# Edge layers on units of two buckets; the attention layer sums scaled rows by fp32 products

## The diff under test

Both edge layers run on 13 units of two buckets (one unit of one bucket) instead of 25 buckets: one VectorE or ScalarE instruction covers both buckets where it can, gathered rows have two slots of two PSUM banks, and a wait covers a unit. In the attention layer VectorE scales into SBUF as fp32, and one fp32 product per bucket adds the scaled rows; the split and its casts and subtractions are gone there. The logits hold the log-weight of both branches of the leaky relu, with the bound subtracted, so that a sum of three parts and a maximum replace four VectorE steps; the one-hot of the targets is made in bf16 for the logits, and ScalarE casts it to fp32r for the gathering. In layer 0 the columns of the degree are left out (256 of 260), and the units are of three sorts: 8 in 13 are scaled by VectorE, cast by ScalarE and subtracted by GpSimd; 2 are made as before; 3 are scaled by ScalarE and added as fp32.

```diff
@@ edge_layer
-        SLOTS = 4 if kind == 1 else 5
-        message = [sb(f"message{i}", [128, FX]) for i in range(10)] if kind == 1 else None
+        message = sb("message", [128, 10, FX])
-        edge_rows = [... nc.psum_tensor(f"edge_rows_{kind}_{i}", [128, 512], F32)) for i in range(SLOTS)]
+        edge_rows = [... nc.psum_tensor(f"edge_rows_{kind}_{i}", [128, 2, 512], F32)) for i in range(2)]
+            hot_targets = [rows[1, h] for h in range(2)]
+            parts = edge_logits[:, 0:13 * 24].rearrange("p (i s c) -> p i s c", s=3, c=8)
-        own = (3, 11, 15, 22) if kind == 1 else tuple(range(TILES))
+        WHOLE = [(2, 7, 12), (0, 4, 9)] if kind == 0 else [tuple(range(PER))] * 2
+        READ = [(4, 10), (2, 7)] if kind == 0 else [(), ()]
+        POOLED = [tuple(u for u in range(PER) if u not in WHOLE[s] + READ[s]) for s in range(2)]
+        by_vector = {0: POOLED, 1: [tuple(range(PER))] * 2}[kind]
+        fin_at = {0: {4: (0,), 5: (1,), 8: (2, 3, 4), 11: (5,)},
+                  1: {4: (0, 1), 5: (2, 3), 8: (4, 5, 6), 11: (7,)}}[kind]
+        root_at = 8
+        wide = F if kind == 0 else FX
+        BACK = 4
@@ gpsimd
+            def second_part(t, slot, u):
+                p = place(slot, u)
+                wait_of(pool, firsts, POOLED, t, slot, u)
+                pool.tensor_tensor(second[:, p, 0:wide], message[:, p, 0:wide], first[:, p, 0:wide].bitcast(F32),
+                                   ALU.subtract).then_inc(seconds, 1)
@@ vector
+            def scale_rows(t, slot, u):
...
+                vec.wait_ge(gathered, number(t, u))
+                vec.wait_ge(summed, number(t, freed(slot, u)))
+                rows_of = edge_rows[(PER * slot + u) % 2][:, 0:n, 0:wide]
                 if kind == 1:
+                    vec.tensor_tensor(
+                        message[:, p, :].rearrange("p n (h e) -> p n h e", e=HX),
+                        rows_of.rearrange("p n (h e) -> p n h e", e=HX),
+                        scale[half][:, b:b + n, :].rearrange("p n (h o) -> p n h o", o=1)
+                        .to_broadcast([128, n, HEADS, HX]), ALU.mult).then_inc(scaled, 1)
...
+            def second_read(t, slot, u):
...
+                wait_of(vec, firsts_read, READ, t, slot, u)
+                for k in range(n):
+                    last = vec.scalar_tensor_tensor(
+                        second[:, p.start + k, 0:wide], edge_rows[(PER * slot + u) % 2][:, k, 0:wide],
+                        scale[half][:, b + k, :], first[:, p.start + k, 0:wide].bitcast(F32), ALU.mult, ALU.subtract)
+                last.then_inc(seconds_read, 1)
@@ scalar
+            def cast_targets(t, slot, half, piece):
+                n = UNITS[slot].sizes[half]
+                edges = slice(*((0, 7 * RANKS) if piece == 0 else (7 * RANKS, n * RANKS)))
+                act.wait_ge(targets_hot, CREDIT + 2 * t + half + 1)
+                act.wait_ge(gathered, number(t, half_before(slot, half)))
+                act.copy(from_target[half][:, edges], hot_targets[half][:, edges]).then_inc(cast, 1)
@@ tensor
@@ gather_logits
-                    pe.matmul(parts[:, b, :, 0:8], from_source[half][:, edges],
-                              m["logit"][:, at(t), :, 0:8].rearrange("p o s c -> p (o s) c"), start=True, stop=True)
-                    last = pe.matmul(parts[:, b, :, 8:12], from_target[half][:, edges],
-                                     m["logit_r"][:, i + b, :, :], start=True, stop=True)
+                    pe.matmul(parts[:, b, :, :], from_source[half][:, edges],
+                              m["logit"][:, at(t), :, 0:8].rearrange("p o s c -> p (o s) c"), start=True, stop=False)
+                    last = pe.matmul(parts[:, b, :, :], hot_targets[half][:, edges],
+                                     m["logit"][:, i + b, :, 8:16], start=False, stop=True)
@@ add
-                for n, message_part in enumerate((first, second)):
-                    last = pe.matmul(sums[slot][:, 0:FX], to_nodes[:, i, :], message_part[spot(slot, i)][:, :],
-                                     start=i == 0 and n == 0, stop=i == TILES - 1 and n == 1)
+                if u in POOLED[slot]:
+                    wait_of(pe, seconds, POOLED, t, slot, u)
+                    pieces = (first, second)
+                elif u in READ[slot]:
+                    wait_of(pe, seconds_read, READ, t, slot, u)
+                    pieces = (first, second)
+                else:
+                    wait_of(pe, scaled if kind == 1 else whole, by_vector if kind == 1 else WHOLE, t, slot, u)
+                    pieces = (message,)
+                for k in range(n):
+                    hot = to_nodes[:, i + k, :]
+                    if len(pieces) == 1:
+                        hot = hot.bitcast(F32)
+                    for j, piece in enumerate(pieces):
+                        last = pe.matmul(out, hot, piece[:, p.start + k, 0:wide], start=i + k == 0 and j == 0,
+                                         stop=i + k == TILES - 1 and j == len(pieces) - 1)
@@ tile
+                for u, half, v, nxt in steps(t, slot, more):
+                    gather(t, slot, u)
+                    if u >= BACK:
+                        add(t, slot, u - BACK)
+                    elif last is not None:
+                        add(last, 1 - slot, PER + u - BACK)
+                    if nxt and v == 1:
+                        turn_sources(*nxt, 0)
+                    if nxt and kind == 1 and v == 2:
+                        gather_logits(*nxt)
+                    if nxt and v == 4:
+                        turn_sources(*nxt, 1)
```

More of the change, by code:

```diff
@@ L627, in _ @@
             vec.wait_ge(step, n.now())
-            vec.scalar_tensor_tensor(logits, logits, 0.2, logits, ALU.mult, ALU.max).then_inc(step, n.one())
+            vec.scalar_tensor_tensor(best[:, :, :], best[:, :, :], 0.2, best[:, :, :], ALU.mult, ALU.max
+                                     ).then_inc(step, n.one())
             vec.tensor_reduce(flag[:, 1:2], small[:, :], AX.X, ALU.max).then_inc(step, n.one())
+            vec.wait_ge(step, n.now())
+            vec.tensor_tensor(cat[:, :, 0:4], m["hl"][:, :, :], best[:, :, :], ALU.subtract).then_inc(step, n.one())
+            vec.scalar_tensor_tensor(cat[:, :, 4:8], m["hl"][:, :, :], 0.2, best[:, :, :], ALU.mult, ALU.subtract
+                                     ).then_inc(step, n.one())
             vec.wait_ge(step, n.now())
@@ L1141, in _, with __init__, of @@
             pool.nop()
+class Unit:
+    def __init__(self, slot):
+        self.buckets = ([(2 * u, 2) for u in range(12)] + [(24, 1)]) if slot == 0 else (
+            [(0, 1)] + [(2 * u - 1, 2) for u in range(1, 13)])
+        self.half = [0] * (6 + slot) + [1] * (7 - slot)
+        self.sizes = [12 + slot, 13 - slot]
+        self.starts = [0, 12 + slot]
+        self.first_of = [0, 6 + slot]
+        self.last_of = [5 + slot, 12]
+    def of(self, bucket):
+        return next(u for u, (i, n) in enumerate(self.buckets) if i <= bucket < i + n)
+UNITS = [Unit(0), Unit(1)]
+PER = 13
+AHEAD = 26
 def edge_layer(nc, m, d, kind):
@@ L1164, in edge_layer, with part @@
         summed = sem("summed")
+        if kind == 0:
+            whole = sem("whole")
+            firsts_read = sem("firsts_read")
+            seconds_read = sem("seconds_read")
         if kind == 1:
-            seconds_pool = sem("seconds_pool")
+            cast = sem("cast")
             logits_done = sem("logits_done")
             logits_read = sem("logits_read")
-            step = sem("step")
             exponent = sem("exponent")
         room = 13 * 128 // 2
[L1172 to L1178, removed]
+        def part(n):
+            return m["arena"][0:P, n * room:(n + 1) * room].bitcast(BF16)
+        rows = {(k, h): part(2 * k + h) for k in range(2) for h in range(2)}
+        from_source = [part(4 + h) for h in range(2)]
         from_target = [sb(f"from_target{h}", [P, 13 * RANKS], F32R) for h in range(2)]
@@ L1213, in number @@
[L1213 to L1228, removed]
+        turns = [(0, 6), (6, 7)]
@@ new lines, in edge_layer, with number, wait_of, place @@
+        BACK = 4
+        def number(t, u):
+            return PER * t + (AHEAD + u + 1)
+        def wait_of(eng, of, among, t, slot, u):
+            s, base = (slot, 0) if u >= 0 else (1 - slot, -1)
+            u = u if u >= 0 else u + PER
+            each = len(among[0])
+            eng.wait_ge(of, each * t + (AHEAD + each * base + sum(1 for k in among[s] if k <= u)))
+        def place(slot, u):
+            i, n = UNITS[slot].buckets[u]
+            at_ = (5 * slot + i) % 10
+            return slice(at_, at_ + n)
@@ new lines, in freed, with half_before, following, steps @@
+        def freed(slot, u):
+            i, n = UNITS[slot].buckets[u]
+            last = i + n - 1 - 10
+            return UNITS[slot].of(last) if last >= 0 else UNITS[1 - slot].of(last + TILES) - PER
+        def half_before(slot, half):
```

(233 more changed lines are left out.)

181 lines of the change are left out of this document (72 added, 109 removed).

## What the kernel has to compute

```python
x = _layernorm(x + _L0_gnn_ref(...), axis=-1)   # edge layer, kind 0
x = _layernorm(x + _L1_gnn_ref(...), axis=-1)   # edge layer, kind 1 (attention)
# kind 0
h = x @ kernel
agg = segment_sum(edge_vals[:, None] * h[edge_col], edge_row, N); out = relu(agg + bias)
# kind 1: 4 heads of 64
h = (x @ W).reshape(n, 4, 64); hl = sum(a_l * h, -1); hr = sum(a_r * h, -1)
e = leaky_relu(hl[row] + hr[col], 0.2)
ee = exp(e - segment_max(e, row)[row]); att = ee / segment_sum(ee, row)[row]
out = segment_sum(att[:, :, None] * h[col], row)
```

## The kernel as it stood

| what | value |
|---|---|
| time, median of 3 runs | 1966.28 us (1964.71 to 1967.46) |
| profiled execution: time, span | 1964.21 us, 1962.4 us |
| mean granted clock of TensorE, as a share | 0.917 |
| busy in the span: TensorE, VectorE, ScalarE, GpSimd | 1530.0, 1479.4, 973.9, 615.9 us |
| stretch 380 to 600 us, layer 0: gathering products | 739, two for each bucket |
| stretch 800 to 1200 us, attention layer: gathering products | 876, two for each bucket |
| project, L522: fp32 products of 256 columns | 200 products in 400 records, mean 0.411 us a record |
| scaling of one bucket in the attention layer, L1325 | 0.421 us |

### One profiled run, no edit

How to read it: one execution, slowest core, us unless ns; L and a number is a source line. 1 busy time by engine, 2 the same in 40 slices (tenths; PEclk the granted TensorE clock), 3 DMA queues, 4 the chain that set the end, 5 groups by cost and what they waited for, 6 DMA issues and landing times. The chain is left out here.

```text
span 1962.4 us, 47471 instructions
## 1 busy us (share of the span) xinstructions
PE 1530.0 (78%) x12367; PEld 1392.3 (71%) x12367; DVE 1479.4 (75%) x3471; ACT 973.9 (50%) x2175; POOL 615.9 (31%) x851
## 2 busy tenths in 40 slices
PE   0099779999999847898889988886999979999100
PEld 0045459999999837888888888875999979998000
DVE  3299729999999886888888888874666567776355
ACT  0022258988888734555555555544444444444000
POOL 0200020000000114777777777774000000002284
PEclk9999989999999977999998999998999989999555
DMA  3100003333233002222211222200000000001322
GB/s 107 14 0 0 7 28 112 109 107 107 108 104 108 35 0 93 73 68 71 71 68 68 73 69 71 72 22 0 1 0 0 0 1 0 0 0 28 49 61 65
DMA packets 63476, 96.68 MB, mean 49 GB/s; under 512 B 25879, under 2 KB 37678, under 8 KB 63428
## 3 DMA queue, kind: packets, MB, share of 16 engines
q1 hardware_dynamic: 55028, 92.31, 14.6%
q0 software_dynamic: 4800, 3.59, 0.9%
q10 hardware_dynamic: 3600, 0.23, 0.1%
HBM read 89.25 MB, written 6.82 MB: 49 GB/s over the span
## 5 line engine op out<-in xcount | busy, mean ns | idle before, releaser
L1465 PE MATMUL edge_rows<-hs,from_target 125*128 125x260 f32 x2500 | 558.1, 306 | 28.2 <-DVE message L1325 27.4
L1271 POOL TENSOR_TENSOR second<-message,first 128x260 fp32r<-128x260 f32 x525 | 411.8, 796 | 185.9 <-ACT first L1403 181.8
L1465 PEld LDWEIGHTS edge_rows<-hs,from_target 125*128 125x128 f32 x2500 | 402.8, 199 | 46.2 <-DVE message L1325 33.0
L1477 PE MATMUL sums<-first,to_nodes 128*125 128x260 f32 x1250 | 371.0, 297 | 23.0 <-DVE second L1336 20.8
L1084 PE MATMUL sums<-hs,kept 125*125 125x260 f32 x2500 | 385.1, 295 | 0.8 <-ACT kept L1110 0.8
L1477 PE MATMUL sums<-second,to_nodes 128*125 128x260 f32 x1250 | 361.7, 289 | 0.0
L1403 ACT CAST first<-message 128x260 fp32r<-128x260 f32 x625 | 246.6, 409 | 225.0 <-DVE message L1325 217.8
L1084 PEld LDWEIGHTS sums<-hs,kept 125*125 125x125 f32 x2500 | 321.0, 187 | 1.2 <-issue 1.1
L1325 DVE TENSOR_TENSOR message<-edge_rows,scale 128x260 f32<-128x260 f32 x625 | 254.3, 421 | 71.6 <-PE edge_rows L1465 67.1
L1110 ACT CAST kept<-dense 125x500 fp32r<-125x500 f32 (+1 forms) x350 | 186.1, 532 | 230.5 <-PE dense L1073 230.5
L1033 DVE TENSOR_TENSOR arena<-ids,node_pairs 128x1000 bf16<-128x1000 bf16 (+1 forms) x300 | 215.4, 761 | 90.6 <-PE dense L1073 85.3
(11 more groups left out here) (172 smaller groups left out, 1902.2 us busy)
## 6 DMA issues: line engine op xcount, KB each, us to landing
arena<-rows_dram SPq DMA_DIRECT2D x100, 406.2 KB
arena<-rows_dram SPq DMA_DIRECT2D x100, 375.0 KB
targets_dram<-hx SPq DMA_DIRECT2D x25, 127.0 KB
x_sb<-in_x SPq DMA_DIRECT2D x1, 3125.0 KB
out_dram<-x_sb SPq DMA_DIRECT2D x5, 625.0 KB
w_sb<-in_w SPq DMA_DIRECT2D x4, 256.0 KB
dst_w<-in_dst ACTq DMA_DIRECT2D x25, 9.0 KB, 1.7
src_w<-in_src SPq DMA_DIRECT2D x25, 9.0 KB, 1.7
```

Source lines behind the costliest of these rows:

```text
L1271: pool.tensor_tensor(second[spot(slot, i)][:, :], message[spot(slot, i)][:, :], first[spot(slot, i)][:, :].bitcast(F32), ALU.subtract).the ...
L1465: last = pe.matmul(edge_rows[i % SLOTS][:, 0:FX], from_target[half][:, b * RANKS:(b + 1) * RANKS], m["hs"][:, part, i, :], start=part == 0 ...
L1477: last = pe.matmul(sums[slot][:, 0:FX], to_nodes[:, i, :], message_part[spot(slot, i)][:, :], start=i == 0 and n == 0, stop=i == TILES - 1 ...
```

## Expected

TensorE was to bound the attention layer: 0.245 + 0.46 + 0.055 + 0.105 = 0.865 us a bucket, 0.875 with waits, against 0.914, so 25 us less. With nothing for layer 0: 1941 us, 8 times in 10 between 1915 and 1968.

## Measured

New time over old: 1.0126, so slower.

After the change the kernel takes 1991.66 us (median of 4 runs, 1990.65 to 1992.58) against 1966.87 us before, measured beside it: 1.0126 times as long, interval 1.0109 to 1.0144. It is 25 us slower. The two edge layers moved in opposite directions.

What follows compares the result with a forecast made beforehand.

Steps and rivals of the forecast that it cites:

- a layer of TensorE alone: Attention layer: VectorE, ScalarE and GpSimd lose work and none is near the limit; TensorE gets more, without gaps.
- this layer's gain: Attention layer: 0.875 us a bucket against 0.914, 0.04 us in 625 buckets, 25 us less.
- that of the logits: Attention layer, TensorE: logits take 0.105 us a bucket, the target half loading bf16 (0.10 us) instead of fp32r (0.20 us).
- The fp32 product: Attention layer, TensorE: one fp32 product a bucket costs up to 0.48 us, taken as 0.46 us.
- A hundredth put down for waits: Attention layer: waits raise the sum of 0.865 us a bucket to 0.875 us.
- The rival named beside the forecast: Attention layer: clock stays at 0.93, 0.935 us a bucket, 13 us more, 1979 us; slower in all had chance 0.17.
- The step that failed: Layer 0: TensorE's dearer products fill slack, VectorE's shorter work meets waits and GpSimd's disturbance; change counted as nothing.
- the two causes: Layer 0: VectorE waits for ScalarE in two units it subtracts itself, and GpSimd disturbs VectorE; counted as nothing.
- the slack: Layer 0: TensorE's room against VectorE's 0.596 us a bucket, filled by fp32 products costing 0.04 us more on average.

## Review

### Why the prediction was wrong

The forecast was 1941 us, faster; measured were 1991.66 us, slower.

- Right in mechanism: the attention layer becomes a layer of TensorE alone. It is busy 50.0 us of 50 in the changed layer, VectorE 34, ScalarE 17.
- Undersized: this layer's gain. The forecast had 0.875 us a bucket and hence 25 us. Measured were 0.800 us a bucket, without waits, and a layer of 505.1 us in place of 568.9, 64 us less. The term most off is that of the logits, taken at 0.105 us a bucket. In the changed kernel the 26 logit products of 13 buckets start in the 0.66 us before the next gathering, 0.05 us a bucket:

```profile
1008.50 0.18 PE L1547 MATMUL edge_logits<-logit,arena 125*128 x1
...
1009.16 0.73 PE L1578 MATMUL edge_rows<-hs,from_target 125*128 125x260 f32 x4
```

- The fp32 product was taken at 0.46 us, slightly too dear: in the changed kernel's last sums 18 records last 4.11 us with 0.38 us for one, so they start 0.22 us apart, and a product of two records costs 0.44 us. A hundredth put down for waits was not needed. With 0.24 for gathering and 0.05 each for turns and logits, 0.02 of the 0.800 us stay unassigned.
- The Trainium skill ("FP8 and Floating Point Precision", section "TensorE Precision Notes") counts four passes through the array for true fp32. If an fp32r product, which starts 0.12 us after the one before it here, is taken for one pass, four make an estimate of 0.48 us; the trace has 0.44.
- The rival named beside the forecast, a clock that stays at 0.93 in the attention layer, did not happen: from 900 us to the end of the layer the profile shows 1.00.
- The step that failed is the one that put the change in layer 0 at nothing ("I count nothing there"). Layer 0 lost 95 us: 471.1 us against 375.6, 0.749 us a bucket against 0.596. With layer 0 put back and the attention layer left as changed the kernel took 1898.2 us, 93 us less than with the whole change. That is more than the 51 us by which the forecast missed; the larger gain of the attention layer hid the rest.
- The forecast had seen the two causes, "waits for ScalarE in the two units that it subtracts itself" and "GpSimd disturbs it", but it compared only sums of work: VectorE's got shorter and TensorE's was taken to fit into the slack, so nothing was put down. What bounds layer 0 after the change is no engine's work but waits, above all for PSUM slots. Before, five slots of one bucket stood against the way gather, ScalarE, VectorE; after, two slots of two buckets.
- The slack did not hold all of the dearer products either. With those two units and GpSimd's subtraction out of the way TensorE was busy 294.6 us of 300 and a bucket took 0.611 us, not the 0.596 of before: 0.015 us, some 9 us in all.

The main cause: in layer 0 TensorE stands still for slots and one-hots that hang on ScalarE and then VectorE. Its waits rose from 0.039 to 0.166 us a bucket, 0.127 of the 0.153 us that a bucket lost. Of 66.6 us of waits in 300, 28.6 were for slots that VectorE frees after ScalarE, 20.5 for turns behind late one-hots, 12.5 for slots that ScalarE frees alone. When the two units a tile that both engines read from PSUM went the way of the other eight (scaled by VectorE, cast by ScalarE, subtracted by GpSimd), with more work for VectorE and GpSimd, the kernel took 1943.2 us instead of 1991.7: 48 us, half the loss, and the waits fell to 0.080 us a bucket. That few slots are enough to cause such waits was shown on the old layer 0: two slots instead of five with the same work cost 185 us (2083.0 against 1898.2 us). Those two slots hold one bucket each, where the changed layer's hold two; no run gave the changed layer more slots, so how much of its loss more slots alone would return is not shown.

The second cause is GpSimd beside VectorE. With GpSimd's subtraction cut to 8 columns the kernel took 1966.4 us, 25 us less, and a one-hot of 896 columns on VectorE took 0.68 us instead of 1.04. TensorE itself waited only 0.7 us in the whole layer for GpSimd's result, so its effect is read as the disturbance of VectorE; no run separated the two. In the changed kernel the one-hots that run beside a subtraction are the long ones: of 640 columns, 1.01 us beside one and 0.54 us without. The Trainium skill ("SBUF — State Buffer", section "Who interferes with whom") says that VectorE's copies and scalar operations in their two-port modes share a pair of ports with GpSimd, one blocking the other for a whole instruction. The trace agrees as far as these 1.01 and 0.54 us go; which ports the one-hots take is not seen in it.

With both removed, the two units on the other way and GpSimd at 8 columns, the kernel took 1912.8 us. The 15 us that still part it from the 1898.2 us with the old layer 0 lie within what the fp32 products of a fifth of the buckets can cost: 0.44 - 0.24 = 0.20 us, times 125 buckets, 25 us. The 0.026 us a bucket that the waits do not account for make 16 us. This share was worked out and not run by itself.

### What to carry to other kernels

When one engine frees a buffer only after another has read it, compare the time from the filling to the release, with whatever both engines do in between, with the number of buffers times the pace of the filler; sums of work per engine did not show it here. Larger units halve the instructions, but with the same PSUM they also leave fewer slots, and each is held longer. In this layer 0 the relief of VectorE, the busiest engine, came to nothing because waits between engines took over, so a layer in which the busiest engines have all become less busy is to be read by its waits.

### What the runs showed that was not expected

- The clock did not follow the busy share. In layer 0 after the change TensorE was busy 41.2 us of 50 and was granted 1.00; in the attention layer before it was busy 44.9 of 50 and was granted 0.93. No run was made to find out why.
- Four buckets of 25 in a tile, those read twice from PSUM, cost half of layer 0's loss: 48 of 95 us.
- Cutting the slots of the old layer 0 from five to two cost 185 us where 50 were expected: a slot went round in 1.79 us and not in the 1.35 us of its own instructions.
